# Moments of a norm later in ScalarE's order, and q and k pieces by halves, spaced, in the order in which the maxima read them

### Which function is being tuned?

```python
def _L2_conv_ref(x, ...):                     # L3 alike, without qkv bias; adds xn instead of x
    h = _group_norm(x, gn_weight, gn_bias)    # 8 groups
    qkv = jnp.einsum('bchw,oc->bohw', h, qkv_weight) + qkv_bias[None, :, None, None]
    qkv = qkv.reshape(B, 3, HEADS, hd, H * W)             # 8 heads of 32 channels
    q, k, v = (qkv[:, 0], qkv[:, 1], qkv[:, 2])
    attn = jnp.einsum('bncd,bncf->bndf', q, k) * hd ** (-0.5)
    attn = jax.nn.softmax(attn, axis=-1)
    out = jnp.einsum('bndf,bncf->bncd', attn, v)
    proj = jnp.einsum('bchw,oc->bohw', out.reshape(B, C, H, W), proj_weight) + proj_bias[...]
    return x + proj

x = _L0_conv_ref(x, ...)   # group norm, attention over channels (32 x 32 per head)
x = _L1_conv_ref(x, ...)   # one head of 32 channels, N x N scores
x = _L2_conv_ref(x, ...)
x = _L3_conv_ref(x, ...)
```

### What does the change do?

`("norm", layer)` keeps VectorE's `mv`, and ScalarE's moments become an event of their own, `("moments", layer)`, one event later in the order. The four pieces of a half of the heads, which stood as q0, q1, k0, k1, stand as q0, k0, k1, q1; the `hi`/`lo` pair is chosen by `(m + i) % 2`, so that neighbours still alternate. `paced` puts the two matmul chunks of a piece in neighbouring slots, with the transfers in the second of them, and a piece every four or five slots; `spread` laid all chunks evenly over 14 slots. TensorE's first maxima wait for the pieces that they read: q0 and k0 at a = 0, k1 at a = 1, q1 at the next group.

```diff
 def normalise(layer):
     return ([("stats", layer, t, i) for t in range(T) for i in range(NQ)]
-            + [("norm", layer), ("side", layer, "mean"), ("power", layer)]
+            + [("norm", layer), ("moments", layer), ("side", layer, "mean"), ("power", layer)]
             + [("apply", layer, t, i) for t in range(T) for i in range(NQ)])
...
+def place_operands(layer, t):
+
+    q, k = split_operand(layer, 2 * t), split_operand(layer, 2 * t + 1)
+    return q[:2] + k + q[2:]
...
+    def paced(first, step, pieces):
+
+        return at([first + step * i + c for i in range(len(pieces) // 2) for c in (0, 1, 1)], cut(pieces))
...
-            a += [(0, ("load",))] + at((10, 12, 14, 16, 17, 20, 23), normalise(0))
+            a += [(0, ("load",))] + at((10, 12, 14, 16, 17, 20, 22, 24), normalise(0))
...
-            a += at((1, 2, 3, 4, 5, 8, 11, 15, 16, 17, 18), normalise(3))
+            a += at((1, 2, 3, 4, 5, 8, 10, 12, 15, 16, 17, 18), normalise(3))
...
-              + [(3, 0, spread(0, 14, late3) + spread(SCALED, end, out2),
+              + [(3, 0, paced(0, 4, late3) + spread(SCALED, end, out2),
...
-                  + at((17, 17, 18, 18, 19, 23, 25, 28, 29, 30, 31), out1[T * NQ + 1:]),
+                  + at((17, 17, 18, 18, 19, 21, 23, 25, 28, 29, 30, 31), out1[T * NQ + 1:]),
...
-                 (3, 2, spread(1, 15, early2), [(3, 3, 8, 32, 0, 23), rows(3, 3, 27), (2, 0, 0, 8, 24, 31)]),
+                 (3, 2, paced(1, 5, early2), [(3, 3, 8, 32, 0, 23), rows(3, 3, 27), (2, 0, 0, 8, 24, 31)]),
...
-                 (2, 0, spread(0, 14, late2) + spread(SCALED, end, out3),
+                 (2, 0, paced(0, 4, late2) + spread(SCALED, end, out3),
...
+    def split_home(m, i):
+
+        return (m + i) % 2
...
-                            act.wait_ge(stacked[i], b.until(STACKED[i], e))
+                            m, home = e[3], split_home(*e[3:])
+
+                            act.wait_ge(stacked[home], b.until(STACKED[home], e))
                             act.wait_ge(*filled(b, e))
...
-                                act.activation(hi[i][:, :], side_bank, ACT.Identity, bias=bias).then_inc(hi_ready, 1)
+                                act.activation(hi[home][:, :], side_bank, ACT.Identity, bias=bias).then_inc(hi_ready, 1)
...
-                    elif e[0] == "norm":
-                        act.wait_ge(vstep, b.after(VSTEPS, e))
+                    elif e[0] == "moments":
+                        act.wait_ge(vstep, b.after(VSTEPS, ("norm", e[1])))
...
-                        if a == 0 and (layer == 1 and g == 0 or layer != 1 and g % NQ == 0):
-
-                            ms = [0] if layer == 1 else [g // NQ * 2, g // NQ * 2 + 1]
-                            for i in range(2):
-                                pe.wait_ge(stacked[i], b.last(STACKED[i], [("stack", layer, m, i) for m in ms], e))
+                        m = 0 if layer == 1 else g // NQ * 2
+                        if layer == 1:
+                            first_use = [(0, a)] if g == 0 and a < NQ else []
+                        elif g % NQ:
+                            first_use = [(m, 1)] if a == 0 else []
+                        else:
+                            first_use = {0: [(m, 0), (m + 1, 0)], 1: [(m + 1, 1)]}.get(a, [])
+                        for piece in first_use:
+                            home = split_home(*piece)
+                            pe.wait_ge(stacked[home], b.last(STACKED[home], [("stack", layer) + piece], e))
```

### What did one profiled run look like?

How to read it: one execution, slowest core, us unless ns; L and a number is a source line. 1 busy time by engine, 2 the same in 40 slices (tenths; PEclk the granted TensorE clock), 3 DMA queues, 4 the chain that set the end, 5 groups by cost and what they waited for, 6 DMA issues and landing times.

```text
span 3032.1 us, 36216 instructions
## 1 busy us (share of the span) xinstructions
PE 2834.0 (93%) x13152; PEld 1401.0 (46%) x13152; DVE 1858.0 (61%) x3293; ACT 1551.2 (51%) x2794; POOL 2178.6 (72%) x746
## 2 busy tenths in 40 slices
PE   7879999999999999999999999999999999999998
PEld 4444445544455444544445444454444544444442
DVE  1346665566756667566665666656675566767672
ACT  2214555445545555455564455544555445555554
POOL 3208787687767778677786778768777587798877
PEclk9879999999999999999999999999999999999999
DMA  2070343303433135233340334412343313433340
GB/s 83 19 95 16 44 72 58 51 19 44 85 44 54 33 46 90 31 44 57 44 86 13 43 58 71 58 28 32 54 72 58 46 23 44 72 45 44 44 58 15
DMA packets 74388, 150.87 MB, mean 50 GB/s; under 512 B 9121, under 2 KB 10657, under 8 KB 74210
## 3 DMA queue, kind: packets, MB, share of 16 engines
q1 hardware_dynamic: 74210, 148.56, 32.4%
HBM read 20.46 MB, written 16.78 MB: 12 GB/s over the span
## 4 chain that ended last, share of the span: by engine, by line
PE 63%; DMA 12%; ACT 8%; DVE 7%; POOL 6%; issue 3%; SPq 1%; ACTq 0%; POOLq 0%; DVEq 0%
PE psum L1308 15%; PE psum L1333 11%; PE psum L1277 10%; DMA Q<-lo 7%; PE psum L1252 5%; PE psum L1221 5%; PE psum L1229 4%; ACT prob L926 4%; POOL acc L822 3%; PE psum L1329 3%; DVE maxpart L1058 3%; DMA K<-hi 3%; POOL vT L822 2%; DMA Q<-max_rows 2%; PE psum L1154 2%
## 5 line engine op out<-in xcount | busy, mean ns | idle before, releaser
L1058 DVE TENSOR_REDUCE maxpart<-psum 128x1 f32<-128x512 f32 x2176 | 1411.7, 683 | 789.3 <-PE psum L1277 764.6
L926 ACT ACTIVATE prob<-psum 128x512 f32<-128x512 f32 x2176 | 1223.5, 596 | 935.0 <-PE psum L1308 888.1
L822 POOL TENSOR_TENSOR acc<-acc,prob 128x2048 f32<-128x2048 f32 (+1 forms) x322 | 1151.6, 3576 | 170.2 <-ACT prob L926 141.2
L1308 PE MATMUL psum<-Q,K 104*128 104x512 f32 x2048 | 1080.6, 529 | 94.3 <-ACT prob L926 73.5
L1277 PE MATMUL psum<-K,Q 96*128 96x512 f32 x2048 | 837.3, 411 | 32.1 <-DMA K<-hi 17.9
L1308 PEld LDWEIGHTS psum<-Q,K 104*128 104x128 f32 x2048 | 390.0, 191 | 798.8 <-ACT prob L926 487.3
L822 POOL TENSOR_TENSOR vT<-vT,prob 128x2048 f32<-128x2048 f32 x123 | 560.7, 4558 | 16.9 <-ACT prob L926 4.6
L1333 PE MATMUL psum<-prob,vT 128*32 128x512 f32 x4096 | 571.3, 618 | 0.0
L1277 PEld LDWEIGHTS psum<-K,Q 96*128 96x128 f32 x2048 | 398.3, 195 | 178.3 <-issue 89.3
L822 POOL TENSOR_TENSOR acc<-prob 128x2048 f32<-128x2048 f32 (+1 forms) x58 | 212.0, 3656 | 333.2 <-PE psum L1354 168.2
L1333 PEld LDWEIGHTS psum<-prob,vT 128*32 128x32 f32 x4096 | 99.8, 109 | 197.7 <-ACT prob L926 117.6
(11 more groups left out here) (138 smaller groups left out, 2129.2 us busy)
## 6 DMA issues: line engine op xcount, KB each, us to landing
Q<-hi SPq DMA_DIRECT2D x128, 256.0 KB
K<-hi SPq DMA_DIRECT2D x128, 256.0 KB
Q<-lo SPq DMA_DIRECT2D x64, 256.0 KB
K<-lo SPq DMA_DIRECT2D x64, 256.0 KB
scratch<-xa SPq DMA_DIRECT2D x8, 1024.0 KB, 4.0
xb<-scratch SPq DMA_DIRECT2D x8, 1024.0 KB, 4.9
xa<-in_x SPq DMA_DIRECT2D x7, 1024.0 KB, 8.4
out<-hb SPq DMA_DIRECT2D x7, 1024.0 KB, 5.7
```

The costliest lines, as they stand in the source:

```text
L822: pool.tensor_tensor(total, first if a == 1 else total, this, ALU.add).then_inc(added, 1)
L926: act.activation(prob[STEP_STARTS.slot(b, start)][:, j, :], score_bank[(SCORES.rank[b.n][e] - 1) % SCORE_BANKS], ACT.Exp, scale=1.0 if lay ...
L1058: dve.tensor_reduce(maxpart[layer][:, a // NQ, a % NQ:a % NQ + 1], bank, AX_X, ALU.max).then_inc(max_free, 1)
L1308: pe.matmul(score_bank[(r - 1) % SCORE_BANKS], left, right, start=True, stop=True).then_inc(score_full, 1)
```

### What were the times without the change?

| | |
|---|---|
| median of 3 runs | 3036.81 us (3025.49 to 3037.48) |
| profiled execution, its own time / span | 3033.91 us / 3032.1 us |
| TensorE busy | 2834.0 us (93%) |
| GpSimd / VectorE / ScalarE busy | 2178.6 (72%) / 1858.0 (61%) / 1551.2 us (51%) |
| 0 to 330 us: TensorE busy, granted clock | 270.92 us, 0.89 |
| 1420 to 1784 us (364 us, one steady image): TensorE busy, granted clock | 346.38 us, 0.99 |
| chain that ended last | TensorE 63%, DMA 12%, ScalarE 8%, VectorE 7%, GpSimd 6% |

### What was predicted before the run?

TensorE was taken to bound the kernel, busy about 346 of 364 us per steady image. 3037 - 15 (wait for K) - 15 (wait for the exponentials) = 3007 us, range 2983 to 3033 us.

### Faster or slower?

Change in run time: -2.6%.

The kernel took 2951.36 us (median of 4 runs, 2945.54 to 2960.69) against 3036.8 us before: a ratio of 0.9736, 95% interval 0.9712 to 0.976. By the ratio that is 80 us less, where the forecast of 3007 us had 30.

A forecast was written before the change was run, and what follows sets the result against it.

The forecast's parts named there:

- the wait for K: TensorE's first maximum of a group waits for all four pieces, 17.9 us in 10 waits; 15 us taken off.
- the wait for exponentials: TensorE's wait for ScalarE's exponentials, 75.2 us in 120 waits; 15 us estimated back.
- ScalarE's other waits: Other causes said to share TensorE's 75.2 us wait for the exponentials: evacuations, row copies, sums; no separate size.
- spacing would clear ScalarE's early waits for hi and shrink the late ones: Eight or ten slots between users of one hi buffer, not about seven: most early waits go, late ones shrink.
- the first image would stay: The first image was taken as unchanged, with no term in the sum.
- The forecast's way to a slower kernel: Later pieces and mean push value pieces against normalisation: TensorE waits some 3 us more per image, about 3055 us; slower: 0.05.

### Why the prediction had the side right and the size wrong

The forecast was 3007 us, faster; measured were 2951 us. The main cause of the gain is that TensorE no longer stands still at three kinds of places, and, no longer standing still, runs less often at half clock. Its idle time fell from 198.1 to 152.6 us (45.5 us), and the price of half clock, estimated as half of TensorE's busy time at half clock, from 82 to 43 us (39 us); together that is 84.5 us of the span's 85.8. By parts, the q and k pieces did most: alone they took the kernel to 0.985 of its time (47 us less), the moments alone to 0.994 (19 us); some 14 us more came only with both, about as much as the noise allows. Taken out of the whole change, the moments cost 33 us of the gain, the spacing 39, the order 52.

- **The step that failed: each wait was priced at its idle time alone.** The sum took 15 us for the wait for K and 15 us for the wait for exponentials, and nothing for the clock. In the trace of before, a 2.65 us wait behind the moments was followed by granted clock 0.50, and eight value matmuls took 1.93 us there, 1.07 us in the change. Nearly half of the gain is of this kind. The trace of before showed a mean granted clock of 0.971, with 163.9 us of TensorE's busy time at half clock, and the forecast didn't ask behind which waits that lay.
- **The wait for the exponentials was taken too small by more than half.** 15 us were expected back from 75.2 us; it fell to 38.1 us, by 37.1. The forecast let ScalarE's other waits share it. With the moments moved alone it fell to 48.3 us: ScalarE's standstills before the moments, of 0.7 to 3.3 us in the steady images, had held 26.9 us of TensorE's time. With the pieces alone it fell to 66.8 us.
- **The wait for K was sized nearly right** (15 us expected, 17.9 to 5.7 measured, 12.2), with the right mechanism: k1 goes third, and q1 is awaited a group later. What it omitted is again the clock: per steady image the early group of layer 2 lost 2.5 us of idle time and 1.9 us of half clock. With the order put back in the change the wait was 45.5 us and the kernel took 3002.5 us; with all pieces awaited at the first maximum, 51.5 us and 3010.2 us. In the spacing of the change, order and waits work only together; by themselves, with even slots, the two gave 22 us.
- **That spacing would clear ScalarE's early waits for hi and shrink the late ones came true, but TensorE felt only the late ones.** Per steady image ScalarE's waits for stacking transfers fell from 2.5 us to none in the early group of layer 2 and from 8.6 to 4.3 us in the two late groups; with even slots put back they were 1.7 and 9.2 us. Yet the early group took 36.2 us spaced or spread. The late ones, with a piece every four slots, took 41.5 and 41.9 us against 43.5 us; with even slots put back the kernel took 2991.5 us, about 39 us more than the change, some 5 of which lie, in its profile, ahead of anything that the spacing touches.
- **That the first image would stay was wrong by a little:** from the first score of the last group of layer 1 in it to the first score of layer 2, across the gap with the pieces, it took 93.6 us rather than 98.8; with the moments alone it was 98.6, with even slots put back 93.4, but with the old order put back 99.9 and with all pieces awaited at once 102.7, so this is order and waits.
- **The forecast's way to a slower kernel did not come.** Later pieces and a later mean were to push the value pieces and the following norm against each other, for about 3055 us. But the group with the value pieces of layer 2, right after the early pieces that end later, took 34.8 us in all kernels.

What stays open: TensorE's busy time less the price of half clock is not the same in all kernels. It was 2752.0 us before and 2750.7 us after, but 2763.2 us with the moments moved alone, 2764.3 us with even slots put back, and 2740.1 us with the pieces alone. So moving the moments added some 11 us and spacing took 11 to 14 us away, which cancel in the whole change. What lies behind these two is not shown.

### What carries over to other kernels?

In a kernel that TensorE bounds, a wait can cost more than its idle time: in the group with two norms 1.6 us less idle time made the group 3.1 us shorter. Ask the windows for the granted clock behind each of the longest waits, and put it in the sum. An instruction that waits on a slow partner belongs later in an in-order engine's program, behind work that is ready. A wait for parts of an operand pays only if the order of production puts first what is read first; test the two together, since with either one taken out of this change 52 to 60 us were lost.

### What did the runs show of the hardware?

Half clock did not follow from a stall's length alone. In the kernel before, the same 2.65 us wait behind the moments came seven times, once an image; behind six of them a spell of half clock began, and behind the one that ended at 1398.19 us there was none, as the windows show:

```profile
1396.00:1399.00 3.00, 0.81 (x3) 0.60 (x4) 2.14 (x7) 1.90 (x5) 3.00 (x1) 1.00 0.00 0
1399.00:1402.00 3.00, 2.92 (x17) 1.50 (x16) 2.64 (x10) 1.75 (x4) 0.50 (x2) 1.00 0.00 0
```

Nor do parts add up: when the moments alone were moved, the eight spells behind them went, but the count after 330 us fell only from 24 to 21; with all three kinds of stall thinned it fell to 9, with the moments, the spacing or the order left out to 14 to 18. The Trainium skill's page "TensorE: Matmul & The Clock Gate" (Part 1: The HAM clock gate) says that throttled is the default state and activity releases it; the rows agree in part: half clock follows low busy time in one place (0.32 of 4.00 us busy before a window at 0.50) and not in the other (0.81 of 3.00 us busy, and 1.00 behind it).
